# One transformer layer with adaptive norms: a new instruction order, row tiles for more score units, smaller GpSimd pieces

### What does this kernel compute?

```python
h = layernorm(x) * (1 + ca) + sa                       # ca, sa ... from silu(c) @ wmod
q, k, v = rope(h @ Wq + bq), rope(h @ Wk + bk), h @ Wv + bv   # 16 query heads, 4 key heads, d = 16
scores = einsum('bhgnd,bhsd->bhns', q, k) / sqrt(d)    # the 4 query heads of a group are summed
y = softmax(where(tril, scores, -inf)) @ v             # 4 heads, 1024 x 1024, causal
x = x + ga * (y @ Wo + bo)
h = layernorm(x) * (1 + cb) + sb
routed = sigmoid(h @ w_router + b_router) > 0.5
u = h + (rmsnorm(h) @ wv + bv) @ wo
mlp = (silu(rmsnorm(u) @ w_gate) * (rmsnorm(u) @ w_up)) @ w_down      # 256 -> 704 -> 256
x = x + gb * where(routed, u + mlp, h)
```

### What does the change do?

The list ORDER is written anew: the same 1450 steps, in another order and with other banks. Forty `prob` units were marked for row tiles; now 65 `prob` and 20 `max` units are, 85 in all. On GpSimd the 128x512 operations of `ffl` and `fin` become 128x256 ones, twice as many. The list is cut to its beginning and end here.

```diff
@@ -43,6 +43,7 @@
 WARM, WIDE = 14, CH // (2 * KB * B)
 
 FILL = {('qkv', 0): 6}
+HALVES = slice(0, CH // 2), slice(CH // 2, CH)
 
@@ -110,65 +111,65 @@
 ORDER = """
-ldx ldx ldx ldx pzero asetw stats setw pmodc vmodc rstd1 norm1 norm1 xT4 xev qkv5 stats norm1 norm1 xT4 xev qkv4 asetb
-setb pmod amod rstd1 norm1 norm1 xT6 xev norm1 norm1 xT7 qkvb qkvb rope pprep0 afwv vkeys sthi qkv6 xev aprep pprep1
-aw1 gmod stlo qkvb qkv7 qkvb gprep stats rstd1 norm1 stack4 stack6 rope stk max4 max0 stk mxr mxr sthi stlo aprep max6
-max2 max4 stack0 mxr stack6 stk aprep mxr mxr max2 max0 max4 mxr stk mxr max2 max0 mneg mtT6 mrow max6 mxr mxr mxr ldW
-ldB ldG ldG max2 max0 max4 mxr mxr mxr max6 mxr mxr mrd prob2' aprep awd exp norm1 gprep max0 max4 prob6' max2 mxr mxr
-exp prob0' max6 prob4' exp norm1 norm1 gprep gw1 gprep gwd pmask max0 exp mxr mxr mxr pv2 prob4' prob6' pmask pv
-prob0' exp exp pmask exp prob4' exp mneg mtT3 mrow mrd ldx pmask pv pv ycopy yT2 xT3 xev xT4 wob woh ldx stats ytm
-ynT5 ynev prob2 prob0 rstd1 wol norm1 wo5 x1 rstd2 norm1 norm1 norm2 exp exp norm1 prob6' exp prob2' prob0' pv5 prob6
...
-sil fft ffhi gate1 h2hi h2lo ffhi up4 sil gate0 gate5 fflo sil fft sil up4 up5 fin ffl fft ffhi fflo ffhi fft fflo
-down4 sum ffhi gate5 sil up4 fft ffhi ffl store down0 fflo down1 sum fin down0 sum store store store store sum store
-store fin
+stats asetw vkeys rstd1 norm1 norm1 norm1 pmodc pzero setw norm1 xT6 vmodc setb xT7 xev stats qkv4 rstd1 pmod xev
+asetb norm1 qkvb norm1 norm1 norm1 qkv6 xT5 qkvb pprep0 xev xT7 rope amod qkv5 afwv gmod pprep1 xev sthi stats qkv4
+aw1 stlo qkvb stack6 qkvb stack2 stk rope stk max0 max6 mxr sthi mxr max0 aprep max4 stlo max2 mxr stack6 gprep mxr
+stack0 stk ldW ldx ldx ldG mxr max4 gw1 mxr stk max6 mneg wob mtT0 mxr mrow max2' mxr aprep max6 mrd ldB max4 mxr max2
+mxr aprep max0 gprep mxr max4' rstd1 mxr prob6' prob2' exp mxr norm1 prob0' exp max6' mxr exp pmask max2 aprep gprep
+max4 mxr max0 mxr pv7 woh mxr prob2 max4' exp mxr max0 pmask prob2' norm1 mxr exp max4 prob2 mxr pv exp pmask prob2
+prob0 mneg exp pv exp stats pmask mtT5 mrow norm1 pv xT1 norm1 ycopy gprep mrd ldx ldx xev yT4 ytm awd wol gwd ynT0
+ynev ldW prob2' prob4' exp wo6 prob0' exp x1 prob2' exp pv5 ldx ldx wob rstd2 exp prob0' wo4 rstd1 exp norm2 prob6' pv
+exp prob2' x1 prob0' exp pv exp hT2 stats rstd2 prob6' hhi prob0' exp norm1 pv norm1 hlo exp xT4 stats prob2 qkv6 exp
...
+up0 sil route gate5 fft ms2 ffhi rs2 up2 fflo sil h2 h2 gate0 fft up3 sil down1 h2T7 down6 h2hi ffhi h2lo ffhi fflo
+ffl gate5 sum fft sum ffhi gate1 fin sil fflo up4 sil up1 fft ffhi store gate0 fft fflo ffhi up5 ffl sil down7 fft
+ffhi down0 sum fflo down3 sum fin down6 sum store fin sum store
 """.split()
 
@@ -574,8 +575,10 @@
                     m = n * NG + LO_P
                     wait("ffhi", m + 1)
                     blocks = slice(GROUPS[LO_P][0], GROUPS[LO_P][1] + 1)
-                    pool.tensor_tensor(flat(fflo[:, n % 2, blocks, :]), fft[:, m % 2, :],
-                                       flat(ffhi[:, n % 2, blocks, :]).bitcast(F32), ALU.subtract).then_inc(S["ffl"], 1)
+                    lo, hi = flat(fflo[:, n % 2, blocks, :]), flat(ffhi[:, n % 2, blocks, :]).bitcast(F32)
+                    for half in HALVES:
+                        i = pool.tensor_tensor(lo[:, half], fft[:, m % 2, half], hi[:, half], ALU.subtract)
+                    i.then_inc(S["ffl"], 1)
                 elif kind == "fin" and (b, n) == (B - 1, NJ - 1):
                     continue
                 elif kind == "fin":
@@ -583,9 +586,11 @@
                     if n == 0:
                         pool.wait_ge(s_gate[b % 2], 16 * (b // 2) + 16)
                     z = zbuf[:, (b * NJ + n) % Z_PAIRS]
-                    then(pool.tensor_tensor(z, z, over_two(gate_b[:, b % 2, :]), ALU.mult))
-                    pool.tensor_tensor(xres[:, b % NX, two, :], xres[:, b % NX, two, :], z, ALU.add
-                                       ).then_inc(S["fin"], 1)
+                    x = xres[:, b % NX, two, :]
+                    pool.tensor_tensor(z[:, 0], z[:, 0], gate_b[:, b % 2, :], ALU.mult)
+                    then(pool.tensor_tensor(z[:, 1], z[:, 1], gate_b[:, b % 2, :], ALU.mult))
+                    pool.tensor_tensor(x[:, 0], x[:, 0], z[:, 0], ALU.add)
+                    pool.tensor_tensor(x[:, 1], x[:, 1], z[:, 1], ALU.add).then_inc(S["fin"], 1)
 
         @block.tensor
         def _(pe):
```

More of the change, by code:

```diff
@@ L118 @@
-exp prob0' max6 prob4' exp norm1 norm1 gprep gw1 gprep gwd pmask max0 exp mxr mxr mxr pv2 prob4' prob6' pmask pv
-prob0' exp exp pmask exp prob4' exp mneg mtT3 mrow mrd ldx pmask pv pv ycopy yT2 xT3 xev xT4 wob woh ldx stats ytm
-ynT5 ynev prob2 prob0 rstd1 wol norm1 wo5 x1 rstd2 norm1 norm1 norm2 exp exp norm1 prob6' exp prob2' prob0' pv5 prob6
-exp wo2 pv exp exp prob0' exp x1 rstd2 prob6' exp stats rstd1 pv prob2' prob0' prob6' exp exp pv exp hT2 hhi prob0
-qkv3 prob6 ldW wob norm2 pmask pv exp ms1 pmask rs1 hlo a2 prob0 xev exp exp pv stats prob6' prob0' exp exp a4 hT6 hhi
@@ L123 @@
[L123 to L167, removed]
@@ L168 @@
-sum sum a1 a0 sum h2 h2T4 h2hi h2lo fin route down5 route ms2 sum gate4 ms2 sil rs2 h2 h2 store gate1 up5 up4 h2T0 fft
-sil fft ffhi gate1 h2hi h2lo ffhi up4 sil gate0 gate5 fflo sil fft sil up4 up5 fin ffl fft ffhi fflo ffhi fft fflo
-down4 sum ffhi gate5 sil up4 fft ffhi ffl store down0 fflo down1 sum fin down0 sum store store store store sum store
-store fin
+stats asetw vkeys rstd1 norm1 norm1 norm1 pmodc pzero setw norm1 xT6 vmodc setb xT7 xev stats qkv4 rstd1 pmod xev
+asetb norm1 qkvb norm1 norm1 norm1 qkv6 xT5 qkvb pprep0 xev xT7 rope amod qkv5 afwv gmod pprep1 xev sthi stats qkv4
@@ new lines @@
+ynev ldW prob2' prob4' exp wo6 prob0' exp x1 prob2' exp pv5 ldx ldx wob rstd2 exp prob0' wo4 rstd1 exp norm2 prob6' pv
+exp prob2' x1 prob0' exp pv exp hT2 stats rstd2 prob6' hhi prob0' exp norm1 pv norm1 hlo exp xT4 stats prob2 qkv6 exp
+pmask norm1 norm2 prob2 xev pv exp a7 ms1 pmask prob2 prob0 exp a4 rs1 exp pv pmask route prob2' norm1 prob0' exp pv
+exp route hT2 pmask xT7 hhi pv ms2 qkv1 qkvb ms2 hlo ycopy rs2 xev qkvb yT5 xT4 rope h2 qkv2 ms1 rs1 a6 xev qkvb ytm
+sthi qkv2 h2 stlo h2T5 qkvb stack0 h2hi route stack2 stk h2lo rope a5 stk max6 max0 mxr sthi ynT2 mxr gate6 ynev stlo
@@ new lines @@
+route sil max2 max0 mxr max4 mxr stack6 mxr max0 stk wo2 mxr stack4 ms2 up3 mneg stk x1 max0' max4' mxr mtT2 gate7
+mrow fft mxr mrd max0 sil ms2 max2' mxr rs2 max4 mxr max0 h2 mxr h2 ffhi h2T7 mxr h2hi prob4' max2 exp h2lo prob0 mxr
+max6' mxr exp max4 mxr pmask max0 rstd1 max2' mxr prob6' wo4 exp mxr prob0' rstd1 pv6 exp x1 woh max2 norm1 max0 pmask
+mxr max4 norm1 rstd2 gate7 mxr norm1 rstd2 mxr prob0' prob2' exp pv exp norm2 prob0' prob4 exp pmask up2 exp sil mneg
+pmask hT3 fft xT5 pv hhi pv ms1 hlo mtT4 up2 fflo mrow rs1 a0 fft xev gate3 mrd norm2 ffhi ffhi gate1 ffl sil route
@@ new lines @@
+ldB ycopy a5 fflo sil hT2 yT3 hhi prob6' ytm prob0' exp down4 hlo exp ynT3 sum down2 wol ms1 route ldW ynev rs1 prob0'
+sum prob6' exp fin prob4' pv3 exp wo2 exp prob0' pv exp norm1 store ldG prob4' a6 exp prob0' route pv exp x1 prob4'
+prob0' exp prob6' pv exp up4 ms2 pmask exp norm1 prob0' fft pv exp ms2 a2 rs2 prob0 route prob4 exp up6 pmask exp
+rstd2 h2 h2 prob4 fft xT0 ffhi pmask wo2 ffhi norm1 pv x1 ms2 ffl prob6' exp pv exp qkv1 norm1 norm1 h2T2 pmask gate4
+h2hi xev h2lo norm2 pv xT5 ycopy qkv0 qkvb hT2 xev qkvb yT6 gate7 fflo hhi rope sil xT3 gate5 ytm ms2 sil qkv1 rs2 hlo
@@ new lines @@
+up0 xev rstd2 up6 fft sthi qkvb qkv0 sil stlo ffhi fft stack2 fflo ffhi stack4 qkvb stk up6 rope stk gate2 fflo h2
+max0 h2 fft sil up3 mxr ffhi max6 fft ms1 max0 mxr sthi ynT3 h2T2 mxr max4 ynev max6 mxr h2hi max0 stlo down5 mxr mxr
+stack6 h2lo down3 stk sum mneg norm2 max0 stack4 mxr max6' stk sum max0 mxr fin max2 max4 mxr gate6 mxr mxr max0 ffl
+store sil ffhi wo3 mxr mtT5 up6 mrow x1 mrd max0 ldx gate2 fft rstd2 mxr ffhi max6' sil wo4 mxr max0 max2 mxr gate6
+fflo mxr max0 sil up7 mxr wob max2' fft prob0' mxr down5 exp x1 prob2 up7 exp sum fflo prob0 max4 pmask exp prob2 mxr
@@ new lines @@
+ffhi down0 woh ffl fft exp max4 ffhi sum pmask prob2 ms1 mxr rs1 pv6 prob0' mneg exp pv exp fflo prob2' prob4' exp
+pmask mtT7 stats exp a1 mrow pmask hT3 fin a2 mrd route pv pv down4 route ycopy hhi ms2 hlo ms2 rstd1 store yT6 sum
+prob2 ytm prob4 exp norm1 prob0 a7 exp rs2 down6 exp rs1 h2 h2 norm1 prob2' sum prob0' exp wol fin pv6 route prob2'
+exp prob4 ynT7 exp xT1 pv ynev rstd2 store a0 xev wo7 exp prob2' x1 pv exp ldx ldG h2T1 ms2 route prob4' pv exp norm2
+prob2' h2hi prob4' exp qkv7 h2lo ms2 pmask exp hT2 norm1 prob0' hhi rs2 prob4' pv exp hlo h2 stats pmask prob2 ms1
@@ new lines @@
+gate0 exp rs1 exp a1 sil pmask prob4' route prob2' norm1 pv rstd1 pv exp a1 up0 route rstd2 exp h2 pmask ms2 xT3 fft
+h2T2 norm1 xev pv norm2 gate0 h2hi ycopy ms2 qkv1 qkvb ldB ffhi ldW rs2 sil up3 norm1 qkvb norm1 h2lo norm1 ms1 fflo
```

(23 more changed lines are left out.)

### What does the profiler show before the change?

One profiled execution on the slowest core, in us unless ns is written; L12 is line 12 of the kernel. 1 busy time (PEld: TensorE's weight loads), 2 busy tenths in 40 slices (PEclk: granted clock), 3 DMA queues, 4 the chain that ended last, 5 costly groups with the idle time before them and its releaser, 6 DMA issues. The chain is left out here.

```text
span 461.7 us, 9486 instructions
## 1 busy us (share of the span) xinstructions
PE 429.8 (93%) x3320; PEld 362.5 (79%) x3320; DVE 355.2 (77%) x796; ACT 307.8 (67%) x640; POOL 182.5 (40%) x262
## 2 busy tenths in 40 slices
PE   5887869888999999999999999999999999999996
PEld 5574344776586688997758999999898698999995
DVE  4689958789988678998847789888985755588565
ACT  2398588775688886537697645667768698636441
POOL 6395546410256210413917204523244423425622
PEclk9999999999999999999999999999999999999999
DMA  6940020000001000010120000000020000000001
GB/s 185 323 142 26 2 98 1 2 1 3 0 3 40 16 1 1 16 55 2 50 62 24 2 1 24 1 26 23 2 59 2 24 23 2 25 1 24 23 25 47
DMA packets 16576, 16.04 MB, mean 35 GB/s; under 512 B 4233, under 2 KB 14926, under 8 KB 16530
## 3 DMA queue, kind: packets, MB, share of 16 engines
q1 hardware_dynamic: 16530, 15.44, 10.7%
HBM read 11.09 MB, written 4.21 MB: 33 GB/s over the span
## 5 line engine op out<-in xcount | busy, mean ns | idle before, releaser
L807 PE MATMUL banks<-gTh,guhi 128*128 128x256 f32 x352 | 101.3, 288 | 0.0
L809 PE MATMUL banks<-gTh,gulo 128*128 128x256 f32 x352 | 98.8, 281 | 0.0
L808 PE MATMUL banks<-gTl,guhi 128*128 128x256 f32 x352 | 98.8, 281 | 0.0
L952 ACT ACTIVATE PT<-banks 128x1024 f32<-128x1024 f32 (+3 forms) x96 | 74.4, 813 | 27.5 <-PE banks L723 22.3
L807 PEld LDWEIGHTS banks<-gTh,guhi 128*128 128x128 f32 x352 | 66.4, 189 | 1.7 <-issue 0.9
L1180 DVE TENSOR_REDUCE mxp<-banks 128x2 f32<-128x1024 f32 (+3 forms) x56 | 62.0, 1142 | 6.4 <-PE banks L698 4.0
L808 PEld LDWEIGHTS banks<-gTl,guhi 128*128 128x128 f32 x352 | 66.5, 189 | 0.3
L809 PEld LDWEIGHTS banks<-gTh,gulo 128*128 128x128 f32 x352 | 66.4, 189 | 0.0
L698 PE MATMUL banks<-QKT 128*128 128x512 f32 (+3 forms) x192 | 49.2, 363 | 7.4 <-ACT QKT L930 3.4
L594 PE MATMUL banks<-wdhi,ffhi 128*128 128x256 f32 x160 | 46.0, 288 | 0.0
L723 PE MATMUL banks<-QKT 64*128 64x512 f32 (+7 forms) x192 | 44.0, 382 | 1.9 <-ACT PT L952 0.9
(11 more groups left out here) (178 smaller groups left out, 1090.3 us busy)
## 6 DMA issues: line engine op xcount, KB each, us to landing
xres<-in_L_attn_x SPq DMA_DIRECT2D x8, 512.0 KB, 4.2
out_x<-xres SPq DMA_DIRECT2D x16, 256.0 KB, 2.1
wm_st<-in_L_wmod SPq DMA_DIRECT2D x1, 1024.0 KB, 9.1
modB<-mod_scratch SPq DMA_DIRECT2D x4, 256.0 KB, 3.4
wg_st<-in_L_ffn_w_gate SPq DMA_DIRECT2D x1, 704.0 KB, 4.9
wu_st<-in_L_ffn_w_up SPq DMA_DIRECT2D x1, 704.0 KB, 6.1
xres<-in_L_ffn_w_down SPq DMA_DIRECT2D x1, 640.0 KB, 5.9
wm_st<-in_L_wmod SPq DMA_DIRECT2D x1, 512.0 KB, 5.5
```

The costliest lines, as they stand in the source:

```text
L807: pe.matmul(out_, guhi[:, k, blk, :], gh, start=(m == 0 and k == 0), stop=False)
L808: pe.matmul(out_, guhi[:, k, blk, :], gl, start=False, stop=False)
L809: i = pe.matmul(out_, gulo[:, k, blk, :], gh, start=False, stop=(m == len(blocks) - 1 and k == KB - 1))
L952: act.activation(PT[:, u % 2, 2 * q:2 * q + 2, 0:CH - q0], both("prob", b, n)[:, :, 0:CH - q0], ACT.Exp, scale=float(D) ** -0.5).then_inc( ...
```

### What were the times without the change?

| | before |
|---|---|
| median of 3 runs | 462.7 us (462.62 to 462.78) |
| the profiled execution, its own time | 463.44 us |
| its span in the profile | 461.7 us, 9486 instructions |
| TensorE busy | 429.8 us (93%) |
| VectorE busy | 355.2 us (77%) |
| ScalarE busy | 307.8 us (67%) |
| GpSimd busy | 182.5 us (40%) |

### What happened to the run time?

Run time stayed within half a per cent, down by 0.29%.

The new kernel takes 462.57 us in the median of 20 runs, beside 462.9 us before, also of 20: the ratio is 0.9971, with a 95% interval of 0.9957 to 0.9985. It is 0.29% faster, some 1.3 us, where 6 us were forecast.

The account below looks back on a forecast made before the run. TensorE was taken to bound the kernel, busy 429.8 of 461.7 us. Row tiles were to save 6 us on the path, GpSimd's pieces little and the head zero: 462.7 - 6 = 456.7 us, range 450 to 463.5 us.

Parts of the forecast that it names:

- the step that priced a row-tiled unit: Score units on TensorE: row tiles save 0.18 us a unit, from 0.52 us each whole against 0.34 us tiled.
- the 8.2 us: Score units on TensorE: the most that 45 more row-tiled units give; 6 us counted on the path.
- That the middle could win only through row tiles: TensorE's middle slices: a reorder wins little unless TensorE has less to do; only row tiles count there.
- almost all at the two ends: TensorE's 31.9 us idle: about 25 us at most in the first ten slices, about 4 us in the last.
- the 25 missing tenths: First ten slices, at 5 to 9 tenths busy: missing tenths of 11.5 us each, about 25 us idle at most.
- The head at zero, with a spread of 4 us: First ten slices, all laid anew: either way by a few us, counted as zero with 4 us spread.
- The loss that the prediction feared there: First ten slices: one more tenth lost each, 11.5 us against 6 us saved, ending at 468 us; slower overall 0.17.
- GpSimd off the path: GpSimd's pieces change little on the path: TensorE does not wait for these subtracts in the middle; no size given.

### Why was the prediction wrong?

The direction was right; the size was not, 1.3 us measured against 6 us forecast. The main cause is the step that priced a row-tiled unit: the 45 further units are worth 2.4 us and not 6. The remaining 1.0 us of the miss is the rest of the change, the new order above all, which the prediction put at zero; a clock at half speed in the head is one part of that rest, some 1.5 us by the run that filled TensorE's gaps, with overlapping intervals.

**The worth of a row tile failed.** The prediction took 0.18 us a unit from two units on row tiles that stand side by side, times 45, and put 6 of the 8.2 us on the path. What the runs showed is that the price goes by the neighbours. With the 40 old marks on the new order the kernel took 465.63 us, 1.0022 of the kernel before beside 0.9971 of the change, so the new marks are worth 2.4 us there, 0.05 us a unit. With the 85 marks put on the old order alone the kernel took 467.4 us, 1.008 of the kernel before, 3.7 us more. That the forecast had the right sign therefore owes much to the order under the marks, which the price of 0.18 us did not look at. A matmul on 64 rows between full-array matmuls delays the one ahead and the one behind by about 0.1 us each, and saves little itself: a lone 512-wide unit went from 0.46 to 0.43 us, and from 0.71 to 0.88 us with its neighbours. 28 lone units cost 0.155 us more each in the median, while a unit that another tiled unit follows gains 0.26 us. From 75 us on, at full clock, the new marks make the score units of the new order 5.8 us cheaper, near the 6 forecast for the whole kernel; but other matmuls, for which the prediction's sum had no term, take 3.5 us of it back. The Trainium skill, "TensorEngine Tiling (Array Packing)", section "Key Properties", says that changing the tiling mode drains TensorE; the trace agrees in that each change from or to the full array cost about 0.1 us. By that sentence alone the price of a unit goes by the changes of mode around it, and the prediction's example held none from or to the full array: its two tiled units stood side by side, with the column-tiled P times V ahead of them and behind.

**That the middle could win only through row tiles was half right.** TensorE does bound it. But idle time was not almost all at the two ends: in the kernel before 5.1 of the 31.9 us lay between matmuls from 115 us on, and the new order took 2.6 us of them out; in the first ten slices there were 22.4 us (the 25 missing tenths that the prediction counted allow 28.9 us, not 25). The new order also made the full-array work dearer. It enters a three-pass stretch 51 times behind a transpose or mask instead of 34, at 0.083 us extra, 1.4 us in all. With the changes of tile shape (3.5 us), three-pass matmuls that nobody touched cost 5.2 us more, which outweighs the 4.9 us by which the idle time of the whole kernel fell.

**The head at zero, with a spread of 4 us, hid a loss that only the trace of the changed kernel shows.** The new order leaves TensorE idle for 3.3 us near 12 us and for 1.6 us near 63 us, and around the end of each the granted clock falls to 1.2 GHz, for 3.4 and 10.2 us. (The loss that the prediction feared there, one more idle tenth in each of the first ten slices, did not come: their idle time fell from 22.4 to 20.1 us.) The clock over the span was 0.979 to 0.989 in 20 executions. With short filler matmuls in these places both falls went, another came at 49 us, and a stretch of 11.1 us took 9.1 us; over the whole kernel the time was 461.35 us (0.9938 of the kernel before, the change 0.9971, with overlapping intervals), and 458.79 us in the one execution with a clock of 1.0. Read against the 462.57 us of the new kernel, that execution and the one at 0.996 (459.69 us) put the half clock at 3 to 4 us, an estimate from two executions with fillers in them; the ratios of the two kernels differ by 1.5 us, and what causes the falls is not shown. The Trainium skill, "TensorE: Matmul & The Clock Gate", section "HAM oscillation — how this bites in real kernels", tells of a kernel whose waits bring TensorE back to half rate before its next work; the trace agrees in that its two falls come with waits, of 3.3 and 1.6 us. But such a wait did not always bring one: with GpSimd's operations whole TensorE waited 2.6 us at the first place and kept its clock, and the kernel before waited 2.3 us near 7 us and 1.5 us near 89 us at a granted clock of 1.0.

**GpSimd off the path: not refuted for what was cut, wrong for what was not.** With the 128x512 operations whole again the kernel took 463.05 us, 0.9993 of the kernel before, 1.0 us more than the change with overlapping intervals, so no worth of the pieces is shown. But GpSimd's uncut 128x1536 subtract of the down projection was moved beside VectorE's `Wo_l`, held a 1x256 subtract for 3.62 instead of 0.42 us, and with it TensorE for 1.7 us. With GpSimd's subtract cut into six, VectorE's took 0.91 us and the kernel 461.35 us, 0.9932 of the kernel before, 1.8 us less than the change with intervals that barely overlap. The Trainium skill, "GPSIMD Engine Reference", section "1. Specifications", has GpSimd share its SBUF interfaces with VectorE and names contention with VectorE instructions that have two SBUF inputs; the trace agrees: the held instruction has two such inputs and ended 0.27 us after GpSimd's.

**What remains open.** The parts do not add up to the microsecond. The new order with the old marks and the pieces measures 1.0 us above the kernel before, with an interval (0.9993 to 1.0051) that holds no change at all, and the clock falls at other times from one execution to the next. A fall of the clock does not always show in the time: of the kernel before, four executions with a clock of 0.986 to 0.99 took 463.65 to 463.72 us, no longer than its median of 463.74 us. And whether row tiles help to bring the clock down is open: with the 85 marks on the old order 7 of 10 executions had a clock of 0.99 or less, without them 7 of 31, but on the new order it fell with the old marks too.

### What carries over to other kernels?

Price a row-tiled matmul with its neighbours, from the start of the matmul ahead to the second one behind; gather tiled units beside each other, and leave lone ones whole. Beside column-tiled work they came out even here (0.01 us dearer in the median of twelve). Before a reorder, look for every long GpSimd operation that it puts beside a VectorE operation with two SBUF inputs on the path, and cut that one first. Look at the granted clock behind a gap of one or two microseconds on TensorE: two such gaps of the new kernel came with half clock, for 3.4 and 10.2 us, though not every gap of that length does.

### What was not expected of the hardware?

A row of tiny work can wait as long as a large one: VectorE's 1x256 subtract took 3.62 us beside GpSimd's 3.44 us. Row tiles on an order that was not laid for them made the kernel 0.8% slower. And a change of tile shape is charged to the neighbours: the full-array matmul behind a tiled one costs 0.224 us instead of 0.119 us, so only a part of the price stands at the tiled unit itself.
